# A fused attention and expert-gate kernel: key stack loaded copy by copy, value products on a count of their own, and an epilogue with a second bank

### What does this kernel compute?

```python
# x: (8, 1024, 256); 16 heads of 16; 8 experts, 2 chosen for each token
x = x + 0.5 * ffn(layernorm(x))
x = x + attention(layernorm(x))
x = x + 0.5 * ffn(layernorm(x))

def attention(x):                      # causal
    q, k, v = heads(x @ Wq.T + bq), heads(x @ Wk.T + bk), heads(x @ Wv.T + bv)
    dots = where(causal, -1e9, (q * hd ** -0.5) @ k.T)
    return merge(softmax(dots) @ v) @ Wo.T + bo

def ffn(x):                            # N = 8192 tokens
    probs = softmax(x @ gate_w.T)
    top2_w, top2_idx = top_k(probs, 2)
    keep = bincount(top2_idx) <= cap   # cap = 1.25 * N / 8 = 1280
    # an expert with more than cap choices adds nothing at all;
    # the kept experts add weight * (w2 @ silu(w1 @ x + b1) + b2)
```

### What was edited?

Each copy of a key part is loaded into the stack by a transfer of its own, in place of one transfer that repeats its source. The value products of the first step wait for the eviction of the rows of `v` that they read, in place of the latest eviction. Five plan positions differ. In the epilogue, the gate turns of the last batch's first half go through a second bank, `s_bank[0]`; its order is new, the second half is normalised in pairs of tiles, the output is written in three pieces, and the choice and count of experts for all but the last four tiles stand ahead of the last gate turns.

```diff
-STACK_DMAS = 2 * len(RUNS)
+STACK_DMAS = len(RUNS) + sum(times for _, times, _ in RUNS)
...
-    "otr1": (0, 9), "qk1": (5, 26), "gate0": (4, 19, 23, 31, 43),
+    "otr1": (0, 9), "qk1": (5, 26), "gate0": (4, 19, 23, 31, 36),
...
-    "mtr": ((34, 41), (40, 44), (14, 40), (14, 42)),
+    "mtr": ((33, 40), (39, 42), (14, 40), (14, 42)),
...
+        put(PLACE["end"][-1] + 2, ("outs", 0))
...
-    def norm(c):
-        return ([(0, "lnstat", "last", c, t) for t in range(CT)] + [(0, "lnaggr", "last", c)]
-                + [(0, "lnnorm", "last", c, t) for t in range(CT)])
-
-    plan = [(0, "pv", NGRP - 2), (0, "pv", NGRP - 1), (0, "oev", 1), use("xg", 0, 0), use("xg", 0, 1),
-            use("otr", 3, 1), use("ont", 2), use("lg", 0), use("wo", 2, "last"), use("ont", 3),
-            use("lt", 0, "last"), use("wo", 3, "last"), (0, "out")]
-    return plan + norm(1) + [use("xg", 1, 0), use("xg", 1, 1), use("lg", 1), use("lt", 1, "last")]
+    def side(*a):
+        return (0, "side") + a
+
+    def pair(j):
+        tiles = (2 * j, 2 * j + 1)
+        return ([(0, "lnstat", "pair", 1, t) for t in tiles] + [(0, "lnaggr", "pair", j)]
+                + [(0, "lnnorm", "pair", 1, t) for t in tiles])
+
+    plan = [(0, "pv", NGRP - 2), (0, "pv", NGRP - 1), (0, "oev", 1), use("otr", 3, 1), side(0, "xg", 0), use("ont", 2),
+            side(1, "xg", 1), use("wo", 2, "last"), (0, "outs", 1), side(2, "lg"), use("ont", 3), side(3, "lt"),
+            use("wo", 3, "last"), (0, "outs", 2)]
+    return (plan + pair(0) + [use("xg", 1, 0)] + pair(1) + [(0, "top2b",)]
+            + [use("xg", 1, 1), use("lg", 1), use("lt", 1, "last")])
...
-                            eng.dma_start(k_stack[rows, hq, :, :].rearrange("r h c -> r (h c)"),
-                                          part_dram[hq, 1, part, :, :].rearrange("(d h) c -> d (h c)", h=HG)
-                                          .partition_broadcast(times)).then_inc(sig.stack_in[hq], 16)
+                            for copy in range(times):
+                                rows = slice((r + copy) * HD, (r + copy + 1) * HD)
+                                eng.dma_start(k_stack[rows, hq, :, :].rearrange("r h c -> r (h c)"),
+                                              part_dram[hq, 1, part, :, :].rearrange("(d h) c -> d (h c)", h=HG))\
+                                   .then_inc(sig.stack_in[hq], 16)
...
+                elif kind == "side":
+                    k, what, *j = a
+                    eng.wait_ge(sig.side_full, k + 1)
...
+                elif kind == "top2b":
+                    eng.wait_ge(sig.side_free, 4)
+                    top2(1, TOP2_EARLY, NT - CT)
+                    eng.drain()
+                    nc.vector.tensor_reduce(late_counts[:, :], tables[1][0][:, 0:NT - CT, :].rearrange("p t e -> p e t"),
+                                            AX.X, ALU.add)
...
-            top2(1, TOP2_EARLY, NT)
-            count_chosen(tables[1][0])
+            top2(1, NT - CT, NT)
+            eng.drain()
+            nc.vector.tensor_reduce(counts[:, :], tables[1][0][:, NT - CT:NT, :].rearrange("p t e -> p e t"), AX.X,
+                                    ALU.add)
+            eng.drain()
+            nc.vector.tensor_tensor(counts[:, :], counts[:, :], late_counts[:, :], ALU.add).then_inc(counted, 1)
...
                 if what == "v":
+                    v_taken[a[0]] = n("use", 2)
...
                     if hg == 0 and not back and jb % 2 == 0 and diag:
-                        eng.wait_ge(sig.misc_free, n("use", 1))
+                        eng.wait_ge(sig.misc_free, v_taken[jb // 2])
...
+                elif kind == "side":
+                    k, what, *j = a
+                    wait(eng, sig.side_free, k)
+                    if what == "xg":
+                        if k == 0:
+                            eng.wait_ge(sig.xn_ready, n("lnnorm"))
+                        last = tensor_transpose_tiles(side_bank, xn, 2 * j[0])
+                    elif what == "lg":
+                        last = tensor_gate_logits(side_bank, xg_t)
+                    else:
+                        last = nc.tensor.transpose(side_bank[:, 0:P], lg_t[:, :], ident[:, :])
+                    last.then_inc(sig.side_full, 1)
```

More of the change, by code:

```diff
@@ L259, in use @@
         return (0, "use") + a
-    def norm(c):
-        return ([(0, "lnstat", "last", c, t) for t in range(CT)] + [(0, "lnaggr", "last", c)]
-                + [(0, "lnnorm", "last", c, t) for t in range(CT)])
-    plan = [(0, "pv", NGRP - 2), (0, "pv", NGRP - 1), (0, "oev", 1), use("xg", 0, 0), use("xg", 0, 1),
-            use("otr", 3, 1), use("ont", 2), use("lg", 0), use("wo", 2, "last"), use("ont", 3),
-            use("lt", 0, "last"), use("wo", 3, "last"), (0, "out")]
-    return plan + norm(1) + [use("xg", 1, 0), use("xg", 1, 1), use("lg", 1), use("lt", 1, "last")]
+    def side(*a):
[9 more added lines that the diff above has]
+            + [use("xg", 1, 1), use("lg", 1), use("lt", 1, "last")])
 WALK_SEMS = ("misc_full", "misc_free", "stats_ready", "rstd_ready", "rstd_sum", "xn_ready", "rest_ready",
              "part2_ready", "part3_ready", "st_full", "exp_done", "sel_done", "pv_done", "o_out", "s_full",
-             "max_done", "mparts_ready", "bo_added", "out_written")
+             "max_done", "mparts_ready", "bo_added", "out_written", "side_full", "side_free")
 Walk = namedtuple("Walk", ("spec", "parts_out", "stack_in") + WALK_SEMS)
-BATCH = {"last": -1, "this": 0, "next": 1}
+BATCH = {"last": -1, "pair": -1, "this": 0, "next": 1}
 def count(plan, kind):
@@ L369, in program @@
         counts = sb("counts", [P, E])
+        late_counts = sb("late_counts", [P, E])
         total = sb("total", [P, E])
@@ L396, in program @@
         misc = pb("misc")
+        side_bank = s_bank[0]
         misc16 = misc[:, :].bitcast(BF16)
@@ L448, in vector_stats, with vector_aggregate @@
             nc.vector.bn_stats(stats[:, t, :], x_tiles(tile, 1)[:, 0, :])
-        def vector_aggregate(eng):
+        def vector_aggregate(eng, tiles=range(CT)):
             eng.drain()
-            for t in range(CT):
+            for t in tiles:
                 last = nc.vector.bn_aggr(mean_var[:, t, :], stats[:, t, :])
@@ L458, in vector_normalise, with pool_rstd @@
                                            rstd[:, t:t + 1], ALU.subtract, ALU.mult)
-        def pool_rstd(eng, fenced, value):
-            nc.gpsimd.tensor_scalar_add(rstd[:, :], mean_var[:, :, 1], EPS).then_inc(fenced, 1)
+        def pool_rstd(eng, fenced, value, t0=0, t1=CT):
+            nc.gpsimd.tensor_scalar_add(rstd[:, t0:t1], mean_var[:, t0:t1, 1], EPS).then_inc(fenced, 1)
             eng.wait_ge(fenced, value)
-            return nc.gpsimd.tensor_tensor(rstd[:, :], rstd[:, :], neg_half[:, :], ALU.pow)
+            return nc.gpsimd.tensor_tensor(rstd[:, t0:t1], rstd[:, t0:t1], neg_half[:, t0:t1], ALU.pow)
         moe_rstd_sum = [sem(f"moe_rstd_sum{i}") for i in range(2)]
@@ L580, in handle @@
                             load_x(chunk, x_in[chunk % LOADS])
+                elif kind == "outs":
+                    t0, tiles = ((0, CT), (CT, 2), (CT + 2, 2))[a[0]]
+                    eng.wait_ge(sig.misc_free, n("use", 1))
+                    eng.dma_start(out[(B - 1) * TB + t0:(B - 1) * TB + t0 + tiles, :, :].rearrange("t p d -> p t d"),
+                                  x_tiles((B - 1) * TB + t0, tiles)).then_inc(sig.out_written, 16)
                 elif kind == "out":
@@ L587, in attention @@
                 walk(sig, handle)
-                eng.wait_ge(sig.out_written, 16 * B)
+                eng.wait_ge(sig.out_written, 16 * (B + 2))
             def ready():
@@ L653, in handle @@
                     eng.wait_ge(sig.stats_ready, n("lnaggr", 1))
-                    pool_rstd(eng, sig.rstd_sum, n("lnaggr", 1)).then_inc(sig.rstd_ready, 1)
+                    part = (2 * a[1], 2 * a[1] + 2) if a[0] == "pair" else (0, CT)
+                    pool_rstd(eng, sig.rstd_sum, n("lnaggr", 1), *part).then_inc(sig.rstd_ready, 1)
                 elif kind == "use" and a[0] == "qk":
@@ L787, in handle @@
                     evict(sig, b, n, hg, *a)
+                elif kind == "side":
+                    k, what, *j = a
+                    eng.wait_ge(sig.side_full, k + 1)
+                    if what == "xg":
+                        taken = nc.scalar.activation(xg_t[:, :, 2 * j[0] * P:2 * (j[0] + 1) * P], pair_view(side_bank),
+                                                     ACT.Copy)
+                    elif what == "lg":
+                        taken = nc.scalar.activation(lg_t[:, :], side_bank[:, 0:P], ACT.Copy)
+                    else:
+                        taken = nc.scalar.activation(logits[1][:, (B - 1) * TB:(B - 1) * TB + CT, :], logits_view(side_bank),
+                                                     ACT.Copy)
+                    taken.then_inc(sig.side_free, 1)
                 elif kind == "weights":
@@ L946, in handle @@
```

(14 more changed lines are left out.)

### What did one profiled run look like?

How to read it: one execution, slowest core, us unless ns; L and a number is a source line. 1 busy time by engine, 2 the same in 40 slices (tenths; PEclk the granted TensorE clock), 3 DMA queues, 4 the chain that set the end, 5 groups by cost and what they waited for, 6 DMA issues and landing times.

```text
span 1461.2 us, 24289 instructions
## 1 busy us (share of the span) xinstructions
PE 1278.9 (88%) x8352; PEld 552.5 (38%) x8352; DVE 1070.3 (73%) x3509; ACT 962.3 (66%) x1701; POOL 396.8 (27%) x508
## 2 busy tenths in 40 slices
PE   3568999999999998999899998999899998998873
PEld 1223333444344433444344433444334433443332
DVE  2169877778787787787787788777787788788542
ACT  1526777677677677676777677677776677666751
POOL 2022422233222322233222322233222323231210
PEclk9778999999999999999999999999999999999985
DMA  3245123143223322243222322243222222220000
GB/s 101 55 98 120 40 51 80 45 94 94 55 66 65 84 63 68 52 95 84 66 66 53 87 69 68 55 94 83 63 67 49 57 68 66 65 55 30 1 1 32
DMA packets 53910, 95.14 MB, mean 65 GB/s; under 512 B 5776, under 2 KB 47376, under 8 KB 47632
## 3 DMA queue, kind: packets, MB, share of 16 engines
q1 hardware_dynamic: 51744, 92.29, 26.6%
q10 hardware_dynamic: 2032, 1.19, 0.3%
HBM read 59.91 MB, written 33.55 MB: 64 GB/s over the span
## 4 chain that ended last, share of the span: by engine, by line
PE 61%; ACT 16%; DVE 13%; issue 6%; POOL 1%; DVEq 1%; DMA 1%; POOLq 0%; SPq 0%; ACTq 0%
PE o_bank L1142 15%; PE s L1123 13%; PE st L1110 11%; PE misc L1064 8%; ACT q_stack L765 5%; DVE s L920 5%; ACT probs L778 4%; PE misc L1059 4%; PE misc L1087 4%; PE misc L481 3%; DVE max_full L924 3%; ACT parts L738 2%; ACT qk L738 2%; PE misc L472 1%; DVE o_tok L988 1%
## 5 line engine op out<-in xcount | busy, mean ns | idle before, releaser
L778 ACT ACTIVATE probs<-st 128x512 f32<-128x512 f32 (+1 forms) x1216 | 634.3, 582 | 228.1 <-PE st L1110 141.3
L920 DVE CUSTOM_DVE_ANT_0 s<-s,causal 128x128 f32<-128x128 f32 (+3 forms) x1024 | 494.4, 503 | 200.6 <-PE s L1123 196.8
L1123 PE MATMUL s<-k_stack,q_stack 96*128 96x512 bf16 (+3 forms) x1536 | 494.6, 334 | 24.7 <-DVE max_diag L920 13.7
L1110 PE MATMUL st<-q_stack,k_stack 108*128 108x512 bf16 (+3 forms) x1536 | 488.5, 331 | 24.0 <-ACT probs L778 21.6
L924 DVE TENSOR_REDUCE max_full<-s 128x1 f32<-128x512 f32 x512 | 350.1, 684 | 37.1 <-PE s L1123 35.8
L1142 PE MATMUL o_bank<-probs,v_aug 128*17 128x512 f32 (+3 forms) x3072 | 325.3, 495 | 20.0 <-ACT parts L738 9.2
L649 POOL TENSOR_SCALAR_AFFINE_SELECT probs<-probs 128x512 f32<-128x512 f32 x256 | 164.8, 646 | 534.2 <-ACT probs L778 534.0
L1123 PEld LDWEIGHTS s<-k_stack,q_stack 96*128 96x128 bf16 x1536 | 149.5, 98 | 381.9 <-DVE max_diag L920 161.6
L1110 PEld LDWEIGHTS st<-q_stack,k_stack 108*128 108x128 bf16 x1536 | 150.5, 99 | 147.1 <-ACT probs L778 69.4
L660 POOL TENSOR_TENSOR qk<-qk,parts 128x512 f32<-128x512 f32 x64 | 74.2, 1159 | 348.7 <-ACT parts L738 348.7
L765 ACT ACTIVATE q_stack<-misc 12x2048 bf16<-12x2048 f32 x64 | 119.7, 1870 | 39.6 <-PE misc L1093 38.2
(11 more groups left out here) (75 smaller groups left out, 821.1 us busy)
## 6 DMA issues: line engine op xcount, KB each, us to landing
part_dram<-parts SPq DMA_DIRECT2D x128, 192.0 KB, 2.8
q_stack<-part_dram SPq DMA_DIRECT2D x32, 384.0 KB
k_stack<-part_dram SPq DMA_DIRECT2D x32, 384.0 KB
x_all<-x SPq DMA_DIRECT2D x16, 512.0 KB, 18.4
q_stack<-part_dram SPq DMA_DIRECT2D x32, 256.0 KB
k_stack<-part_dram SPq DMA_DIRECT2D x32, 256.0 KB
out<-x_all SPq DMA_DIRECT2D x8, 1024.0 KB, 17.5
q_stack<-part_dram SPq DMA_DIRECT2D x32, 128.0 KB
```

The lines of the kernel that those rows point to most:

```text
L778: nc.scalar.activation(probs[:, g % 2, h - part:h + 1, 0:width], st_bank[i % 3][:, 0:share * width] .rearrange("p (h c) -> p h c", c=width ...
L920: nc.vector.tensor_tensor_reduce(out=bank, in0=bank, in1=causal[:, CW - width:CW], scale=1.0, scalar=-BIG, op0=ALU.add, op1=ALU.max, accum ...
L1110: score = nc.tensor.matmul(st_bank[i % 3][:, part * width:(part + 1) * width], k_stack[0:KROWS + MROWS, hg, h, jb * P:(jb + 1) * P], q_sta ...
L1123: nc.tensor.matmul(s_bank[u % 3][:, 0:width], q_stack[0:KROWS, hm, h, ib * P:(ib + 1) * P], k_stack[0:KROWS, hm, h, j0:j0 + width], start= ...
```

### What were the times without the change?

| | us |
|---|---|
| median of 3 executions | 1462.1 (1462.06 to 1463.11) |
| the profiled execution, its time | 1462.96 |
| its span | 1461.2 |
| TensorE busy | 1278.9 (88%) |
| VectorE busy | 1070.3 (73%) |
| ScalarE busy | 962.3 (66%) |
| GpSimd busy | 396.8 (27%) |

### What did the forecast say?

TensorE, busy 88%, was taken to bound the middle, and chains through one bank the ends. 1462.1 less 7 (value products), 6 (epilogue) and 1 (key stack) gave 1448.1 us, range 1438 to 1459.

### Did it help?

Faster: a run takes 2.5% less time than it did.

The changed kernel takes 1428.3 us (1427.1 to 1429.1) against 1462.4 us before: a ratio of 0.9754, with a 95% interval of 0.9742 to 0.9766. The profiled span fell from 1461.2 to 1426.2 us.

The account below looks back on a forecast made before the run.

Parts of the forecast that it names:

- the value products' wait: First step of a batch: two waits for the shared bank's last eviction go; about 12 us in all, 7 counted.
- the epilogue: End of the run, every piece through one bank: together 7 us, of which a lowered clock may take 1.
- the key load: Key stack transfers: six in place of three issues a load; prologue copies may drain sooner, 1 us; steady state a step ahead.
- the plan positions: Five moved positions in the plan: zero, either way by 2 us.
- The bound I had named: Middle of the run, TensorE busy 88%: a wait taken off it is worth at most its own length.
- the gate turns that leave the chain for a second bank: Epilogue: transposes, gate logits and transpose back move to a second bank; about 4.5 us can run while the first waits.
- the head transposes that start earlier: Epilogue: head transposes no longer wait for the normalised tiles, 1 us more.
- a lowered clock: Epilogue: denser use of TensorE at a lowered clock may take 1 us of the 7.
- The selection: Epilogue: last selection shrinks from 12 tiles to 4, its count of 1.08 us to two small operations: 1.5 us.
- The split of the normalisation: Epilogue: second normalisation in pairs adds a round to GpSimd but starts the transposes earlier: zero.
- The strongest way to the other side: Slower ending: three more issues per load and earlier max-row transposes cost 3 us a batch, giving 1472 us; slower 0.05.

### Why was the prediction right in direction and wrong in size?

The time fell from 1462.4 to 1428.3 us, 34 us less; 14 had been forecast, as 7 for the value products' wait, 6 for the epilogue, 1 for the key load and 0 for the plan positions. The main cause is that TensorE, which works in a fixed order and is busy 93% of the middle of the run (850 of the 910 us from 300 to 1210), no longer stands in three places of each batch behind evictions (copies out of a shared bank) that ScalarE makes for others: 2.9 us a batch, 19 us in all. A prologue free of one badly spread load gives 8 us and a shorter epilogue 7, of which 2.7 are a higher granted clock.

- **The value products' wait: right mechanism, halved without cause.** I read 1.7 us a batch of waits from the trace, 12 us in all (that holds, as five waits of 1.3 us and six of 0.4; the stretch read has 5.5 batches, not 5.2), and counted 7, because the matmuls behind were to wait for late exponentials. With this change alone the kernel takes 0.9909 of its time (13.3 us less), and the batch gets 1.84 us shorter. The waits of the score matmuls on the exponentials stay at 13.8 us in the window in which they were 13.9. TensorE is the busiest engine there and was the one that stood, so a wait taken from it stayed taken. The bound I had named, at most the wait's own length, was a little low: 1.84 us came out of waits of 1.7. Missed by 5 to 6 us.
- **The plan positions: called zero, and worth 7 to 8 us.** This step failed by its reading, not by its estimate. The list of TensorE's waits that showed the value products' 6.6 us also had 5.4 us of the logits' transpose waiting for ScalarE's max-row copy; the diff moved that transpose from unit 43, behind the copy filled at unit 40, to 36, ahead of it. With this one position moved the kernel takes 0.9935 of its time (9.5 us less). It saves 0.78 us in the half step of the wait and 0.67 us in the next, where VectorE had lost its lead and TensorE waited for its maxima. The four moved max-row turns cost 0.35 us a batch, by the difference to the kernel in which all five moved; they were the part that I had looked at.
- **The key stack: called 1 us, worth 6 to 8.** I had the place, a projection in the prologue whose result waits for parts to reach DRAM behind stack loads, but not the reason, so I couldn't size it. (The 14.85 us that I called the wait are the transfer's own time; ScalarE waited 12.5.) The load's transfers whose source begins with 3 or 2 copies keep to few of the 16 DMA engines: the share of them that is busy falls to 0.20 (about 3 engines), and to 0.12 and 0.07 (2, then 1) while the compute engines stand. With the load alone changed the wait falls from 12.5 to 6.2 us and the kernel takes 0.9952 of its time (7.0 us less). With one transfer a part kept, and only the rows reordered so that both sides begin with a multiple of 16, it takes 0.9959, the same within the intervals: the spread is the cause, not the number of transfers. The Trainium skill has the rule (DMA: Bandwidth & Descriptors, Rules for kernel authors): the engines used are set by the slowest dimension of a size above one, and a leading repeat of c copies confines the whole transfer to at most c. By that rule the three transfers use at most 3, 2 and 16 engines, and this case agrees: the packet counts leave 21 for the three, if each engine adds one small packet. Of the 8.4 us, 6.8 are there when the last projection of this stretch is copied out (104.18 in place of 110.99 us). The other 1.6 come between it and the first copy of `o_bank`, at a mean granted clock of 0.83 in place of 0.76; they were not taken apart. In the steady state it costs nothing, as I had said: with the load alone changed a batch takes 165.29 us in place of 165.31.
- **The epilogue: 7.5 against 6 forecast, close in part by luck.** From the last copy of `o_bank` to the last add into the outputs it takes 10.9 us in place of 18.0. I had set 5.5 us for the gate turns that leave the chain for a second bank and the head transposes that start earlier, and taken off 1 for a lowered clock. The clock went the other way. Before, it was granted at 0.50 of full speed (1.2 GHz) from 1424 to 1432 us; after, at 1.00 (2.4 GHz) from 1392 to 1404 us. The transposes of `o_raw` and `o_tok` and the first output product shrank with it from 1.13, 1.13 and 3.79 us to 0.64, 0.67 and 2.01, which is 2.7 of the 7.1 us. The other 4.4 are left for what I had set 5.5 for. The higher clock goes with the new epilogue: with the epilogue alone changed both output products took 2.01 us, and in each of the six kernels with the old one at least one took 3.79 or 3.80. Why it holds is open: in the two-microsecond stretches ahead of the fall, 1418 to 1422 us, TensorE was busy 1.04 and 1.14 us, and after, from 1390 to 1396 us, 1.17 to 1.19 with no fall. The selection brought 0.4 us in place of 1.5: the count shrank from 1.08 us to 0.21 and 0.18, but the twelve operations stayed almost as long (about 0.19 us each in place of 0.26), and a new stop of 1.23 us stands among them. The split of the normalisation came out at zero, as forecast: from the last add to the end of the gate turns and the early selection 11.8 us pass as before (1415.01 less 1403.17, and 1449.63 less 1437.81).
- **The strongest way to the other side** was three more issues a load and max rows turned too early, 3 us a batch. With six key transfers a load a batch takes 165.29 us in place of 165.31, so the issues cost nothing there; the early max rows cost a tenth of the 3 us.

The stretches add up: 8.4 us ahead of the first copy of `o_bank`, 19.1 between the first and the last and 7.5 behind it are the 35.0 us by which the spans differ. Of the 19.1, the kernel with the value wait alone has 11.5 and the one with the positions alone 6.8. The 0.8 left lie in the first and the last batch, which aren't steady from kernel to kernel.

### What carries over to other kernels?

Before a plan position is called neutral, look for the moved use in the list of waits: here a use three places behind a 1.87 us eviction of the same bank stood for the 1.1 us left of it, and the engine that it feeds lost its lead as well. A wait on the busiest engine was worth its full length here, and a little more; halve it only if the next wait in the trace says so. When a piece of a chain gets shorter with the same work, look at the granted clock of both stretches before the gain is put down to the new order. When a transfer repeats its source, see which dimension comes first, and look at the share of DMA engines that are busy while something waits: a share near c/16 may be a transfer on c engines, and here the stores queued behind it paid for it.

### What did the runs show of the hardware that was not expected?

- Loads that keep to few DMA engines hold up the stores issued behind them. The parts' stores issued from 90.08 us on let the load that waits for them go only at 106.61 us; in the changed kernel they were issued from 89.44 us on and that load went at 99.94. The Trainium skill (DMA: Bandwidth & Descriptors, Queues, rings and completion order) says that each engine takes its descriptors in ring order, which is what this looks like; no run here shows the rings themselves.
- VectorE stopped for 1.23 us between two of the twelve short operations of the last selection, with nothing that the profile shows to wait for, in the changed kernel (at 1419.24 us) and with the epilogue alone (at 1448.88 us), after the same operation. Before, the same row of operations ran without it. It ate most of what the smaller selection saved. Its cause was not tried.
- The same output product took 3.79 us at a granted clock of 0.50 and 2.01 at 1.00, and a reordered epilogue changed which of the two it got, 1.78 us on the chain.
- The middle of the run is steady to some hundredths of a microsecond: a batch takes 165.31 us before, 165.29 with either of the two other key loads and 165.30 with the epilogue alone. So 0.25 us a batch could be read from single profiles. The ends are not steady: the first copy of `o_bank` lay from 130.15 to 134.26 us with the old key load and from 124.35 to 124.72 with the spread ones, the last batch took from 159.75 to 162.69 us in these four kernels, and the stretch behind the last copy from 41.43 to 43.04 us with the old epilogue.
